# Layer 2 of a four-layer GNN: GpSimd copies the bins' columns, TensorE reads them at fixed addresses

**Trace summary.** One profiled execution on the slowest core, in us unless ns is written; L12 is line 12 of the kernel. 1 busy time (PEld: TensorE's weight loads), 2 busy tenths in 40 slices (PEclk: granted clock), 3 DMA queues, 4 the chain that ended last, 5 costly groups with the idle time before them and its releaser, 6 DMA issues.

```text
span 12945.3 us, 236102 instructions
## 1 busy us (share of the span) xinstructions
PE 7113.9 (55%) x82225; PEld 6808.7 (53%) x82226; DVE 6741.6 (52%) x7051; ACT 1639.0 (13%) x4432; POOL 8648.9 (67%) x8470
## 2 busy tenths in 40 slices
PE   3445445480047799777997779994222222222223
PEld 3444444480047799677887779994222222222223
DVE  8999999931034588644897448872111111111111
ACT  0000000000012233222222223321000000000000
POOL 5777777777788766787663005635777777777776
PEclk7666666655555699655997559997565566555655
DMA  4222212110058744588775774441111111111111
GB/s 106 88 83 88 66 61 64 61 63 13 1 170 260 224 124 124 174 260 247 230 232 178 232 231 133 123 112 49 20 20 19 20 19 20 20 19 20 19 20 25
DMA packets 1027599, 1306.67 MB, mean 101 GB/s; under 512 B 244302, under 2 KB 829392, under 8 KB 1025007
## 3 DMA queue, kind: packets, MB, share of 16 engines
q1 hardware_dynamic: 261352, 530.65, 13.7%
q0 software_dynamic: 317440, 452.07, 13.3%
q10 hardware_dynamic: 448704, 322.58, 8.4%
HBM read 877.54 MB, written 524.56 MB: 108 GB/s over the span
## 4 chain that ended last, share of the span: by engine, by line
POOL 44%; PE 27%; issue 20%; DVE 6%; DVEq 1%; SPq 1%; ACT 0%; DMA 0%; POOLq 0%; ACTq 0%
POOL ov L720 23%; POOL sorted_attr L650 17%; PE ps L1364 14%; PE ps L1407 11%; POOL zlo L673 4%; DVE ov L1181 3%; DVE ov L1175 1%; PE ps L1484 1%; PE ps L1471 1%; SPq L449 0%; ACT ov L782 0%; PE ps L1448 0%; PE ps L1450 0%; DVE ov L1177 0%; DVEq L1137 0%
## 5 line engine op out<-in xcount | busy, mean ns | idle before, releaser
L720 POOL DMA_INDIRECT ov<-table,idx x3224 | 3085.3, 957 | 1217.5 <-issue 981.8
L1420 PE MATMUL ps<-ov 128*48 128x112 f32 x6448 | 1161.0, 373 | 2919.2 <-DVE ov L1214 2919.2
L650 POOL DMA_INDIRECT sorted_attr<-h x2236 | 2197.3, 983 | 725.9 <-issue 681.1
L1420 PEld LDWEIGHTS ps<-ov 128*48 128x48 f32 x6448 | 1098.5, 191 | 2981.5 <-issue 2981.5
L703 POOL DMA_INDIRECT ov<-z,idxb x1488 | 1522.6, 1023 | 1711.3 <-issue 1189.7
L1364 PE MATMUL ps<-big,ov 125*128 x39168 | 1826.6, 212 | 1370.8 <-DVE ov L1107 801.8
L1364 PEld LDWEIGHTS ps<-big,ov 125*128 125x128 bf16 x39168 | 1700.7, 118 | 1496.7 <-issue 1469.8
L1407 PE MATMUL ps<-ov 128*48 128x112 f32 x23808 | 2342.8, 260 | 122.4 <-DVE ov L1181 122.4
L1407 PEld LDWEIGHTS ps<-ov 128*48 128x48 f32 x23808 | 2277.1, 123 | 187.8 <-ACT ov L812 85.0
L1107 DVE TENSOR_SCALAR ov<-ov,pidx 125x2048 bf16<-125x2048 uint8 x816 | 1080.3, 1324 | 1888.3 <-PE ps L1364 1211.9
L1312 PE MATMUL ps<-ov,big 128*128 128x96 f32 x6448 | 1070.2, 347 | 1268.4 <-DVE ov L972 652.4
(11 more groups left out here) (165 smaller groups left out, 4916.7 us busy)
## 6 DMA issues: line engine op xcount, KB each, us to landing
z<-ov ACTq DMA_DIRECT2D x816, 384.0 KB
ov<-zlo SPq DMA_DIRECT2D x816, 256.0 KB
sorted_attr<-nought SPq DMA_DIRECT2D x124, 768.0 KB
ov<-sorted_attr SPq DMA_DIRECT2D x496, 192.0 KB, 3.2
h<-in_edge_attr_dram SPq DMA_DIRECT2D x86, 624.0 KB
ov<-table,idx POOLq DMA_INDIRECT x3224, 2.3
sorted_attr<-h POOLq DMA_INDIRECT x2236
ov<-z,idxb POOLq DMA_INDIRECT x1488
```

The costliest lines, as they stand in the source:

```text
L650: E_.indirect_dma_start(sorted_attr, bass.IndirectOffsetOnAxis(where[:, q, c:c + 1], 0), of[:, q, c, :], None).then_inc(attr_put[q], 16)
L720: E_.indirect_dma_start(gath[:, b, q, c, :], None, table3, bass.IndirectOffsetOnAxis(idx3[:, b, q * H + c:q * H + c + 1], 0)).then_inc(gat ...
L1420: last = T.matmul(ps[0:D, B_AGG + b, 0:W], gath[:, b, q, c, :], hot3[:, q, c, :], start=(q == 0 and c == 0), stop=(q == 1 and c == H - 1))
```

**Old kernel.**

| what | before |
|---|---|
| median of three runs | 12906.65 us |
| the profiled execution's own time | 12947.29 us |
| its span | 12945.3 us |
| PE, PEld, DVE, ACT, POOL busy | 55%, 53%, 52%, 13%, 67% of the span |
| chain that ended last, by engine | POOL 44%, PE 27%, issue 20%, DVE 6% |
| of it L1364 / L1407 / L720 | 14% / 11% / 23% of the span |
| L1364 matmuls | x39168, 1826.6 us busy, 1370.8 us idle before |
| L782 copies out of PSUM | x816, 653.3 us busy |
| granted clock of TensorE, mean | 0.685 |

**Computes.**

```python
h = relu(layernorm(x)); x = x + segment_sum(h[src] * edge_weight[:, None], dst)            # layer 0
h = relu(layernorm(x)); x = x + (1 + eps) * h + segment_sum(relu(h[src] + edge_attr), dst)  # layer 1
h = relu(layernorm(x)); x = x + relu(segment_sum(edge_weight[:, None] * (h @ w)[src], dst) + b)  # layer 2
h = relu(layernorm(x)); x = x + relu(segment_sum(                                          # layer 3
    (relu(einsum(h, w1[rel])) @ w2[rel])[src, edge_type] * edge_weight1, dst) + bias2)
```

**Patch.** In layer 2 alone, GpSimd reads the four bins' column offsets of a step from `tileoff` and copies the bins' 144 columns (125 x 144 bf16 each) out of `hs` into a held block with two slots, in a part of `ov` that is free then. TensorE waits for that copy, no longer loads the offsets, and reads the held block at addresses fixed in the program. GpSimd's step t waits until TensorE has ended step t - 2. Layers 0 and 1 are as they were.

```diff
--- before.py
+++ after.py
@@ -301,6 +301,9 @@
         assert o + 2 * GI * D <= LATE_AT
 
 
+        held_hs = ov[0:NP, LATE_AT:LATE_AT + QUAD * PIECES * D].bitcast(BF16).rearrange("p (s g k f) -> p s g k f", s=2, g=QUAD, k=PIECES)
+
+
         o = 0
         rows = ov[:, o:o + RING * UNITS * SEG * D].rearrange("p (q u e f) -> p q u e f", q=RING, u=UNITS, e=SEG)
         o += RING * UNITS * SEG * D
@@ -387,6 +390,7 @@
         acc_zeroed = sem("acc_zeroed")
 
         lo_in = [sem(f"lo_in{s}") for s in range(DEEP)]
+        hs_held = sem("hs_held")
         oh_made, z_made, z_out = sem("oh_made"), sem("z_made"), sem("z_out")
         z_stored = [sem(f"z_stored{s}") for s in range(DEEP)]
 
@@ -685,6 +689,20 @@
                 else:
                     pool.wait_ge(nodes_turned, n * GROUPS)
                 E_.memset(accbuf[0:D, :], 0.0).then_inc(acc_zeroed, 1)
+                if n == 2:
+                    pool.wait_ge(hs_ready, (n + 1) * GROUPS)
+
+                    def hold(t, s, i):
+                        need(pool, z_made, t + (n * NQ - 1))
+                        tt = slice(t * QUAD, (t + 1) * QUAD) if isinstance(t, int) else bass.ds(t * QUAD, QUAD)
+                        _, offs = nc.values_load_multi_w_load_instructions(
+                            tileoff[0:1, tt], engines=[pool.engine], min_val=0, max_val=(NI - 1) * PIECES * D,
+                            skip_runtime_bounds_check_because="a bin is one of NI")
+                        for g in range(QUAD):
+                            last = E_.tensor_copy(held_hs[:, s % 2, g].rearrange("p k f -> p (k f)"),
+                                                  hs[0:NP, bass.ds(offs[g], PIECES * D)])
+                        last.then_inc(hs_held, 1)
+                    quads(pool, hold)
                 if n < 2:
                     m0 = JOB_AT[n]
                     layer_job(m0, m0 % 2, m0 // 2)
@@ -1352,17 +1370,21 @@
                 def quad(t, s, i):
                     pe.wait_ge(oh_made, t + (n * NQ + 1))
                     need(pe, z_out, t + (n * NQ - 1))
-                    tt = slice(t * QUAD, (t + 1) * QUAD) if isinstance(t, int) else bass.ds(t * QUAD, QUAD)
-                    _, offs = nc.values_load_multi_w_load_instructions(
-                        tileoff[0:1, tt], engines=[pe.engine], min_val=0, max_val=(NI - 1) * PIECES * D,
-                        skip_runtime_bounds_check_because="a bin is one of NI")
+                    if n == 2:
+                        pe.wait_ge(hs_held, t + 1)
+                    else:
+                        tt = slice(t * QUAD, (t + 1) * QUAD) if isinstance(t, int) else bass.ds(t * QUAD, QUAD)
+                        _, offs = nc.values_load_multi_w_load_instructions(
+                            tileoff[0:1, tt], engines=[pe.engine], min_val=0, max_val=(NI - 1) * PIECES * D,
+                            skip_runtime_bounds_check_because="a bin is one of NI")
                     one_hot = oh[0:NP, s % 2, :].rearrange("p (g q a) -> p g a q", g=QUAD, a=TILES)
                     for g in range(QUAD):
                         for a in range(TILES):
                             c0 = (g % 2) * TILES * D + a * D
                             for k in range(PIECES):
+                                piece_k = held_hs[:, s % 2, g, k, :] if n == 2 else hs[0:NP, bass.ds(offs[g] + k * D, D)]
                                 last = T.matmul(ps[:, B_GROUP + 2 * (s % 2) + g // 2, c0:c0 + D], one_hot[:, g, a, :],
-                                                hs[0:NP, bass.ds(offs[g] + k * D, D)], start=(k == 0), stop=(k == PIECES - 1))
+                                                piece_k, start=(k == 0), stop=(k == PIECES - 1))
                     last.then_inc(z_made, 1)
                 quads(pe, quad)
```

**Effect.** Faster: a run takes 1.1% less time than it did.

| | before | with the change |
|---|---|---|
| median | 12904.76 us (12898.53 to 12914.96, 4 runs) | 12767.62 us (12759.53 to 12774.63, 4 runs) |
| profiled execution, its span | 12947.29 us, 12945.3 us | 12764.81 us, 12762.8 us |
| layer 2's matmuls, first to last start | 7029.1 to 7797.5 us, 768.4 us | 7026.5 to 7658.7 us, 632.2 us |
| the same over 272 steps | 2.83 us a step | 2.32 us a step |

The ratio is 0.9893, 95% interval 0.9876 to 0.991: 137 us faster, 1.1%. Layer 2's steps account for 136 us of it. The two spans differ by 182 us, 45 us more. Of that, 41 us is layer 3's gathers, which the change doesn't touch (3085.3 us busy before, 3044.1 us after).

A forecast was written before the change was run, and what follows sets the result against it. TensorE was taken to bound layer 2's steps at 2.82 us; without its offset load, a DMA floor would leave 2.45 to 2.5 us, 0.33 us less. Over 272 steps that saves 90 us: 12820 us, range 12765 to 12970 us.

The forecast's parts named there:

- TensorE bounds the steps, GpSimd is idle: Layer 2's steps: TensorE paces them at 2.82 us each, VectorE, ScalarE and the stores follow, and GpSimd is idle throughout.
- The gap is the sequencer taking the waits and loading the offsets: Layer 2, before TensorE's 48 matmuls: the 0.34 to 0.54 us put down to "issue" is its sequencer's waits and offset loads.
- Were the whole gap to go, a step would last 2.25 us: Layer 2's step of 2.82 us has 0.58 us that is not matmul; without all of it, 2.25 us would be left.
- The DMA engines set a floor of 2.43 us: Layer 2's stores and loads: a step's 656 KB at about 270 GB/s need 2.43 us, so 2.45 to 2.5 us expected.
- GpSimd's step is about 1.9 us and hides in one TensorE step of 2.3 us: Layer 2: GpSimd's four copies take 1.2 us, wait and loads 0.7 us, hidden behind one whole TensorE step.
- The way to the other side: Layer 2: GpSimd's copies stall 1.3 us behind VectorE's one-hot; 3.2 us steps, 13010 us. Chance of slower by over 0.2%: 0.23.

**Why the time came out near the forecast, but by other terms.**

The forecast was 12820 us, with a range of 12765 to 12970 us. The measured 12767.62 us lies 2.6 us inside the fast end of the range, and the gain was 137 us where 87 us were forecast. That it fell inside is in part luck: the forecast left out two savings in the matmuls (the register operations among them and the clock), put the DMA floor too high, and left out a wait for GpSimd, which took much of the gain back. Without GpSimd's work and that wait, a kernel that read fixed addresses took 12648.9 us, far below the range.

From the 400 us windows in the middle of layer 2 (busy and idle time of TensorE's matmuls over their number / 48, which is a step):

| layer 2 reads the columns | matmuls us | idle us | step us | clock |
|---|---|---|---|---|
| load and 12 register operations (before) | 2.245 | 0.57 | 2.82 | 0.56 |
| load and 1 register operation | 1.90 | 0.48 | 2.38 | 0.80 |
| 12 register operations, no load | 1.88 | 0.06 | 1.94 | 1.00 |
| neither | 1.69 | 0.12 | 1.81 | 0.99 |
| GpSimd's copy, two slots (the change) | 1.83 | 0.49 | 2.32 | 0.86 |
| GpSimd's copy, four slots | 1.78 | 0.25 | 2.03 | 1.00 |

**The main cause.** TensorE's own stream bounded the steps, with a load of the offsets and twelve register operations in each. With both taken away, the columns read at fixed addresses and no copies by GpSimd, the kernel took 272 us less (12648.9 against 12921.1 us). The change takes both away and gives half of it back as TensorE's wait for GpSimd: 137 us (12767.6 against 12904.8 us). Alone, the twelve register operations lengthened the 48 matmuls by 0.19 us at full clock. Alone, the load left a gap of 0.48 us, and the matmuls took 1.90 us at a granted clock of 0.80. Together they cost more than the sum, and TensorE then worked at a mean granted clock of 0.56. In the kernel before, the 48 matmuls with their register operations took 1.98 us in the 19 steps of layer 2 that ran at a granted clock of 1.00 throughout, and 2.28 us in the 219 that ran at 0.50; with the change 150 steps ran at 1.00, and the matmuls took 1.78 us in them. So of the 0.50 us that the change gains, an estimated 0.20 us is the register operations, 0.22 us the clock (the excess over the full-clock time fell from 2.245 - 1.98 = 0.27 us to 1.83 - 1.78 = 0.05 us), and 0.08 us the gap. The clock's part is read from these steps; no run held the clock and changed the rest, and why it rose is not shown. The Trainium skill, "TensorE: Matmul & The Clock Gate", section "What's actually happening", says that the array is throttled by default and that activity releases it; the trace agrees as to the direction: the granted clock was 0.56 with 17.0 matmuls a us and 0.86 with 20.7, though TensorE counts as busy for 79% of the time in both.

**"TensorE bounds the steps, GpSimd is idle": right.** The chain of waits before ran 79.7% through TensorE's matmuls and 19.5% through "issue", and GpSimd had no instruction in layer 2's steps.

**"The gap is the sequencer taking the waits and loading the offsets": right for the load.** With the load and one register operation the gap was 0.48 us; with twelve register operations and no load 0.06 us. The load stood in the trace of before, on TensorE's queue, and needed no inference (duration ns min/median/max in the 400 us):

```profile
L1356 PEldq TENSOR_LOAD <-tileoff x142: 395/736/1016, 7101.4 to 7499.6; - x142
```

The Trainium skill, "DMA: Bandwidth & Descriptors", section "Latency and other measured facts", puts a floor of about 600 ns under a `tensor_load`; the medians here are 684 to 736 ns on TensorE and 827 ns on GpSimd, but the shortest were 329 and 316 ns, below that floor.

**"Were the whole gap to go, a step would last 2.25 us": wrong.** This step took the matmuls' time for fixed. It fell to 1.83 us, and it was there, not in the gap, that 0.41 of the 0.50 us came from. The twelve register operations among the matmuls (42 to 46 ns each) were not in the sum, nor was the clock.

**"The DMA engines set a floor of 2.43 us": wrong.** The 270 GB/s came from two stretches with 233 and 260 GB/s, in which the DMA engines were busy for 0.79 and 0.87 of the time. Carried on to a share of 1.00, the same two stretches give 295 to 299 GB/s and 2.2 us a step (an estimate), so even they did not ask for 2.43 us. The change moved 282 GB/s, and with GpSimd out of the way the same stores and loads moved 362 GB/s, a floor near 1.80 us. The false floor put the expected step at 2.45 to 2.5 us; it was 2.32 us, and over 272 steps that is 35 to 49 us of the 52 us by which the forecast was too slow.

**"GpSimd's step is about 1.9 us and hides in one TensorE step of 2.3 us": too small, and the hiding wrong.** From TensorE's end of the step before last to the end of the last copy it took 2.38 us in the median: 0.12 us to the load, 0.83 us of load, and 1.4 us to the end of the copies. TensorE's 48 matmuls had meanwhile shrunk to 1.83 us, so it could no longer hide whole: TensorE waited 84 us for the copies in 400 us, and 63% of the chain was GpSimd's load, copies and their register operations. The kernel without GpSimd's work had a step shorter by 0.52 us. With four slots of held columns, GpSimd could start its step two steps earlier, and the step fell to 2.02 us.

**The way to the other side, copies standing still behind VectorE's one-hot: present, a quarter of its size with two slots, and about 1.0 us with four.** A copy takes 304 ns in the median, near the 0.30 us of the estimate, but 393 ns in the mean over all of them. That is about 4 x 0.09 = 0.36 us a step, not 1.3 us. In the 400 us, 87 of the 689 copies took over 0.45 us (0.96 us in the mean, 1.36 us at most), and every one of them ended 0.16 to 0.17 us after a one-hot had ended. GpSimd's load of 0.83 us starts 0.1 us after the one-hot of 1.29 us, so most of the one-hot is over before the first copy: one load ran from 7400.14 to 7401.21 us, the one-hot beside it from 7400.05 to 7401.33 us, and the first copy started at 7401.36 us. With four slots GpSimd's copies no longer wait for their load, and one copy of every step took 1.30 to 1.39 us, with the same end. Copies took 564 ns in the mean there and 306 ns in the median, which is about 1.0 us a step, half of GpSimd's 2.02 us. The Trainium skill, "SBUF — State Buffer", section "🔬 SBUF: two separate sides", says that VectorE in a two-port mode and GpSimd hold a shared port pair for a whole instruction and the other waits. The long copies here agree with it, and so do the one-hots that start while a copy runs: they take up to 1.46 us in place of 1.29 us. No run took the one-hot away, so the cause rests on these times.

**What to carry to other kernels.**

The stream of small matmuls here was held up by instructions between and ahead of them: look at the queue's own rows (loads into registers and register operations) of the engine that paces a stage, and count the ones inside the stream as well as the one that makes the gap. When such work goes to an idle engine, compare that engine's step with the new, shorter step of the engine that it frees, and give it more slots than two to run ahead: four slots took layer 2 from 632.2 to 550.6 us here. Then compare the longest of its operations with the median one: here the long ones all ended with an operation of VectorE, and they are what the next change should go at. A throughput seen while nothing waits for it is not a floor.

**What the runs showed of the hardware.**

- A register as the address of a matmul is free (48 matmuls took 1.69 us with registers set once and 1.69 us with fixed addresses). Computing the address between matmuls is not: twelve operations of 46 ns lengthened 48 matmuls from 1.69 to 1.88 us.
- A load of four registers from SBUF took 0.74 us in the median on TensorE and 0.83 us on GpSimd, and with the load and one register operation in a step TensorE stood for 0.48 us, against 0.06 us with twelve register operations and no load.
- Two costs of one stream did not add: 0.14 us and 0.53 us a step alone (1.94 and 2.33 against 1.80 us), 1.02 us together, with the granted clock at 1.00, 0.80 and 0.56. The 1.80 us is also where the stores hold the steps up, so the costs alone may be somewhat larger.
- A copy of 125 x 144 bf16 by GpSimd took 0.31 us, and one of every four took 1.30 to 1.39 us in the kernel with four slots, each of the 197 ending 0.16 to 0.17 us after VectorE's one-hot of 1.29 us. A one-hot that started while a copy ran took up to 1.46 us.
- One core's plain stores and loads ran at 362 GB/s, where layers 0 and 1 of the kernel before had shown up to 269 GB/s over 100 us.
